# A selective scan: softplus finished in PSUM by VectorE, a fifth state buffer, and u stored and loaded in another way

### What is the reference?

```python
proj = x @ x_proj_w.T + x_proj_b                      # 256 -> 64 + 16 + 16
dt_r, Bm, C = jnp.split(proj, [64, 80], axis=-1)
dt = jax.nn.softplus(dt_r @ dt_proj_w.T + dt_proj_b)
A = -jnp.exp(A_log)
dA = jnp.exp(jnp.einsum('bld,dn->bldn', dt, A))
dBX = (dt * x)[..., None] * Bm[:, :, None, :]
# scan along l: h[l] = dA[l] * h[l-1] + dBX[l]   (written as log-steps)
y = jnp.einsum('bldn,bln->bld', h, C)
x = layernorm(x + y)
w_ternary = where(w > delta, 1, where(w < -delta, -1, 0)) # delta = 0.7 * mean(|w|)
x = layernorm(x + (x @ (w_ternary * alpha).T + bias))
```

### What was edited?

`w_z` is gone: w = 1 + e is written over z in PSUM (`misc[h]`) and the logarithm is taken there. The correction and the last sum are VectorE operations on PSUM (`less_v`, `dt_of`) in place of two GpSimd operations and one ScalarE pass per half. `states` has 5 buffers. The store of u's parts is issued from ScalarE's queue. `u_stack` is loaded by tiles of 128 rows and by parts, each part with all its copies in one DMA (12 per chunk for 16), and TensorE waits for the tile that it needs. The slots of some steps move.

```diff
@@ -46,6 +46,7 @@
 PLACES = 4
 ADD_PLACE = 2
 LAG = 3
+STATES = 5
 
 
 
...
@@ -121,7 +122,6 @@
         xt = [sb(f"xt{k}", [P, H, LC]) for k in range(2)]
         proj = sb("proj", [PROJ, LC])
         e_z = sb("e_z", [P, H, LC])
-        w_z = sb("w_z", [P, H, LC])
         dtt = [sb(f"dtt{k}", [P, H, LC]) for k in range(2)]
         a_first = [sb(f"a_first{k}", [P, H, N, NLS]) for k in range(2)]
         u_parts = [sb(f"u_parts{q}", [P, QT, PARTS, D], BF16) for q in range(2)]
...
@@ -131,12 +131,12 @@
         b_diag = [sb(f"b_diag{k}", [P, NBL, BL, N], BF16) for k in range(2)]
         c_all = sb("c_all", [P, NG, NLS, G, LS])
         decay = [sb(f"decay{g}", [P, NLS, G, LS]) for g in range(STREAMS)]
-        states = [sb(f"states{k}", [P, G, LS]) for k in range(4)]
+        states = [sb(f"states{k}", [P, G, LS]) for k in range(STATES)]
         past = sb("past", [P, 2, G])
         carry = sb("carry", [P, STREAMS, G])
 
         xs = [sb(f"xs{k}", [P, LT, D]) for k in range(2)]
-        xnt = w_z[:, 1].rearrange("p (h l) -> p h l", h=H)
+        xnt = e_z[:, 1].rearrange("p (h l) -> p h l", h=H)
         stats = sb("stats", [P, LT, 6])
         mean_var = sb("mean_var", [P, LT, 2])
         mean_scaled = sb("mean_scaled", [P, LT])
...
@@ -207,19 +207,16 @@
                         between()
                     sp.dma_start(b_diag[c % 2][l:P:BL, :, l, :], src[l]).then_inc(S["b_in"], 16)
 
-            def u_save(c, q):
-                sp.wait_ge(u3_ok[q], c + 1)
-                t0 = c * LT + q * QT
-                sp.dma_start(u_scr[t0:t0 + QT].rearrange("t c p d -> p (t c) d"),
-                             u_parts[q][:].rearrange("p t c d -> p (t c) d")).then_inc(u_out[q], 16)
-
-            def u_load(c, q):
-                sp.wait_ge(u_out[q], 16 * (c + 1))
-                t0 = c * LT + q * QT
-                src = u_scr[t0:t0 + QT].rearrange("t c (l k) d -> c l t (k d)", l=BL)
-                for p in range(PAIRS):
-                    sp.dma_start(u_stack[c % 2][p * BL:(p + 1) * BL, q * (NBL // 2):(q + 1) * (NBL // 2), :]
-                                 .rearrange("p (t k) d -> p t (k d)", t=QT), src[UPART[p]]).then_inc(u_in[q], 16)
+            def u_load(c, t):
+
+                if t % QT == 0:
+                    sp.wait_ge(u_out[t // QT], 16 * (c + 1))
+                for part in range(PARTS):
+                    first, copies = UPART.index(part), UPART.count(part)
+                    src = u_scr[c * LT + t, part].rearrange("(l k) d -> l (k d)", l=BL).unsqueeze(0)
+                    sp.dma_start(u_stack[c % 2][first * BL:(first + copies) * BL, t * (LS // BL):(t + 1) * (LS // BL), :]
+                                 .rearrange("p k d -> p (k d)"),
+                                 src.to_broadcast([copies, BL, LS // BL * D])).then_inc(u_in[t], 16)
 
             def store(c):
                 sp.wait_ge(S["xn_ok"], 4 * QT * (c + 1))
...
@@ -245,15 +242,15 @@
                 if s == 8 and exists(nxt):
                     c_load(nxt, 0, 0, "prod_ok", unit(i, 5) + 1)
                 if s == 9 and exists(nxt):
-                    u_save(nxt, 0)
-                    u_save(nxt, 1)
-                    u_load(nxt, 0)
+                    for t in range(QT):
+                        u_load(nxt, t)
                 if s == 9 and exists(i - 2):
                     store(i - 2)
                 if s == 11 and exists(nxt):
                     c_load(nxt, 0, 1, "prod_ok", unit(i, 9) + 1)
                     c_load(nxt, 0, 2, "prod_ok", None)
-                    u_load(nxt, 1)
+                    for t in range(QT, LT):
+                        u_load(nxt, t)
                 if s == 13 and exists(nxt):
                     c_load(nxt, 0, 3, "prod_ok", unit(i, 11) + 1)
                 if s == 13 and exists(i):
...
@@ -310,21 +305,6 @@
             nc.gpsimd.affine_select(out=ident[:], in_=ident[:], compare_op=ALU.not_equal, fill=1.0, base=0,
                                     pattern=[[-1, P]], channel_multiplier=1).then_inc(S["const_ok"], 1)
 
-            def minus_err(c, h):
-
-                n = 2 * c + h
-                pool.wait_ge(S["v_ok"], n + 1)
-                pool.wait_ge(S["t_ok"], n + 1)
-                d = dtt[c % 2][:, h, :]
-                nc.gpsimd.tensor_tensor(d, d, e_z[:, h, :], ALU.subtract).then_inc(S["q_ok"], 1)
-
-            def dt_of(c, h):
-                n = 2 * c + h
-                pool.wait_ge(S["ln_ok"], n + 1)
-                pool.wait_ge(S["q_ok"], n + 1)
-                d = dtt[c % 2][:, h, :]
-                nc.gpsimd.tensor_tensor(d, d, w_z[:, h, :], ALU.add).then_inc(S["dt_ok"], 1)
-
             def u_of(c, h):
                 n = 2 * c + h
                 pool.wait_ge(S["dt_ok"], n + 1)
...
@@ -342,12 +322,8 @@
                 last.then_inc(S["aarg_ok"], 1)
 
             def prep(c, k):
-                if k in (1, 4):
-                    minus_err(c, k // 4)
-                if k in (2, 5):
-                    dt_of(c, k // 5)
-                if k in (3, 6):
-                    u_of(c, k // 6)
+                if k in (4, 6):
+                    u_of(c, (k - 4) // 2)
                 if k == 7:
                     first_decays(c)
 
...
@@ -428,24 +404,21 @@
                 n = 2 * c + h
                 act.wait_ge(S["z_ps"], n + 1)
                 if c:
-                    act.wait_ge(S["q_ok"], n - 1)
+                    act.wait_ge(S["w_ok"], n - 1)
+                if h and c >= 3:
+                    act.wait_ge(S["ffn_ps"], 2 * (c - 3) + 2)
                 nc.scalar.activation(e_z[:, h, :], misc[h][:], ACT.Abs).then_inc(S["abs_z"], 1)
                 act.wait_ge(S["abs_z"], n + 1)
                 nc.scalar.activation(e_z[:, h, :], e_z[:, h, :], ACT.Exp, scale=-1.0).then_inc(S["exp_z"], 1)
-                if c:
-                    act.wait_ge(S["dt_ok"], n - 1)
-                if h and c >= 3:
-                    act.wait_ge(S["ffn_ps"], 2 * (c - 3) + 2)
-                act.wait_ge(S["exp_z"], n + 1)
-                nc.scalar.activation(w_z[:, h, :], e_z[:, h, :], ACT.Identity, bias=1.0).then_inc(S["w_ok"], 1)
-
-            def log_z(c, h):
-
-                n = 2 * c + h
-                act.wait_ge(S["w_ok"], n + 1)
-                act.wait_ge(S["t_ok"], n + 1)
-                nc.scalar.activation(e_z[:, h, :], w_z[:, h, :], ACT.Identity, bias=-1.0).then_inc(S["v_ok"], 1)
-                nc.scalar.activation(w_z[:, h, :], w_z[:, h, :], ACT.Ln).then_inc(S["ln_ok"], 1)
+
+            def w_of(c, h):
+
+                act.wait_ge(S["t_ok"], 2 * c + h + 1)
+                nc.scalar.activation(misc[h][:], e_z[:, h, :], ACT.Identity, bias=1.0).then_inc(S["w_ok"], 1)
+
+            def ln_of(c, h):
+                act.wait_ge(S["q_ok"], 2 * c + h + 1)
+                nc.scalar.activation(misc[h][:], misc[h][:], ACT.Ln).then_inc(S["ln_ok"], 1)
 
             def u_part(c, q, j, ready, count, done):
 
...
@@ -457,6 +430,12 @@
                         act.wait_ge(S["bias_set"], 16 * PARTS)
                 nc.scalar.activation(u_parts[q][:, :, j, :], misc[q][:].rearrange("p (t d) -> p t d", t=QT),
                                      ACT.Copy).then_inc(done, 1)
+
+            def u_save(c, q):
+                act.wait_ge(u3_ok[q], c + 1)
+                t0 = c * LT + q * QT
+                act.dma_start(u_scr[t0:t0 + QT].rearrange("t c p d -> p (t c) d"),
+                              u_parts[q][:].rearrange("p t c d -> p (t c) d")).then_inc(u_out[q], 16)
 
             def b_part(c, j, ready, count, done):
                 act.wait_ge(S[ready], count)
...
@@ -477,16 +456,17 @@
                     nc.scalar.activation(proj[:], misc[0][0:PROJ, :], ACT.Identity, bias=proj_bias[:]).then_inc(S["proj_ok"], 1)
                 if k == 0:
                     exp_z(c, 0)
-                if k == 1:
-                    log_z(c, 0)
+                if k in (1, 3):
+                    w_of(c, k // 3)
+                if k in (2, 4):
+                    ln_of(c, k // 4)
                 if k == 2:
                     exp_z(c, 1)
-                if k == 3:
+                if k == 4:
                     b_part(c, 0, "b_ps", c + 1, "b1_ok")
-                    log_z(c, 1)
-                if k == 4:
+                if k == 5:
                     b_part(c, 1, "brest_ps", 2 * c + 1, "b2_ok")
-                if k == 5:
+                if k == 6:
                     b_part(c, 2, "brest_ps", 2 * c + 2, "b3_ok")
                 if k == 8:
                     for q in range(2):
...
@@ -501,6 +481,8 @@
                 if k == 9:
                     for q in range(2):
                         u_part(c, q, 2, S["urest_ps"], 4 * c + q + 3, u3_ok[q])
+                    for q in range(2):
+                        u_save(c, q)
 
             def rstd_of(c, m):
                 ts = slice(m % 2 * QT, (m % 2 + 1) * QT)
...
@@ -591,10 +573,10 @@
                     dve.wait_ge(S["dbx_ok"], n + 1)
                 else:
```

(59 more changed lines are left out.)

### What does the profiler show before the change?

One profiled execution on the slowest core, in us unless ns is written; L12 is line 12 of the kernel. 1 busy time (PEld: TensorE's weight loads), 2 busy tenths in 40 slices (PEclk: granted clock), 3 DMA queues, 4 the chain that ended last, 5 costly groups with the idle time before them and its releaser, 6 DMA issues. The chain is left out here.

```text
span 936.6 us, 19707 instructions
## 1 busy us (share of the span) xinstructions
PE 725.6 (77%) x7170; PEld 604.2 (65%) x7170; DVE 730.1 (78%) x886; ACT 594.3 (63%) x1141; POOL 805.9 (86%) x808
## 2 busy tenths in 40 slices
PE   3357689697887969788696978879696977969685
PEld 1156577576766757676676767667575866757663
DVE  5048788888787878878787787878889887879982
ACT  4555666667675666767566676756667776665623
POOL 1159898999989899998989999898999999899881
PEclk8559999998999989999998999989999999999997
DMA  2595939495684929377492947749294875829301
GB/s 65 116 204 117 241 88 196 111 206 155 130 251 108 258 46 244 121 169 210 102 255 65 218 137 165 216 105 254 59 224 135 199 183 124 232 65 233 133 1 45
DMA packets 157059, 144.86 MB, mean 155 GB/s; under 512 B 85986, under 2 KB 128292, under 8 KB 156964
## 3 DMA queue, kind: packets, MB, share of 16 engines
q1 hardware_dynamic: 156964, 143.62, 62.3%
HBM read 119.98 MB, written 23.59 MB: 153 GB/s over the span
## 5 line engine op out<-in xcount | busy, mean ns | idle before, releaser
L596 DVE TENSOR_TENSOR_SCAN states<-decay,dbx 128x1024 f32<-128x1024 f32 x256 | 583.8, 2283 | 83.8 <-PE dbx L739 32.3
L404 POOL TENSOR_TENSOR states<-states,c_all 128x1024 f32<-128x1024 f32 x256 | 604.0, 2360 | 21.5 <-DVE states L596 1.6
L739 PE MATMUL dbx<-b_diag,u_stack 128*128 128x64 bf16 x4096 | 292.5, 255 | 109.8 <-DVE states L596 86.1
L739 PEld LDWEIGHTS dbx<-b_diag,u_stack 128*128 128x128 bf16 x4096 | 258.4, 127 | 165.2 <-DVE states L596 105.7
L422 ACT ACTIVATE decay<-dtt,a_neg 128x508 f32<-128x508 f32 x512 | 333.8, 706 | 0.0
L754 PE MATMUL y<-ident,states 128*128 128x128 f32 x2048 | 288.9, 287 | 9.1 <-DVE xs L618 9.0
L754 PEld LDWEIGHTS y<-ident,states 128*128 128x128 f32 x2048 | 242.1, 151 | 10.8 <-issue 10.1
L518 ACT ACTIVATE xs<-xs,shift,rstd 128x256 f32<-128x256 f32 x128 | 69.6, 591 | 49.0 <-POOL shift L362 48.9
L583 DVE TENSOR_TENSOR dbx<-dbx,past 128x8 f32<-128x8 f32 x240 | 39.1, 163 | 67.0 <-POOL past L376 33.5
L458 ACT ACTIVATE u_parts<-misc 128x512 bf16<-128x512 f32 x96 | 51.7, 584 | 52.5 <-PE misc L817 52.4
L376 POOL TENSOR_TENSOR past<-a_first,states 128x8 f32<-128x8 f32 x192 | 41.3, 215 | 42.2 <-DVE states L596 41.9
(11 more groups left out here) (62 smaller groups left out, 496.1 us busy)
## 6 DMA issues: line engine op xcount, KB each, us to landing
c_all<-c_scr SPq DMA_DIRECT2D x128, 512.0 KB, 8.3
u_stack<-u_scr SPq DMA_DIRECT2D x256, 128.0 KB, 7.2
u_scr<-u_parts SPq DMA_DIRECT2D x32, 384.0 KB, 3.7
xt<-in_x_t SPq DMA_DIRECT2D x16, 512.0 KB, 13.5
xs<-in_x SPq DMA_DIRECT2D x16, 512.0 KB, 12.6
out_y<-xs SPq DMA_DIRECT2D x16, 512.0 KB, 7.0
b_diag<-b_scr SPq DMA_DIRECT2D x256, 8.0 KB
b_scr<-b_parts SPq DMA_DIRECT2D x64, 32.0 KB, 1.9
```

Of the source, the lines that this page charges most:

```text
L404: nc.gpsimd.tensor_tensor(hs[:], hs[:], c_all[:, g // H, ls], ALU.mult).then_inc(S["prod_ok"], 1)
L596: nc.vector.tensor_tensor_scan(out=states[n % 4][:].rearrange("p g l -> p (g l)"), data0=decay[g][:, ls].rearrange("p g l -> p (g l)"), da ...
L739: last = nc.tensor.matmul(dbx[n % 2][:, b, :, k::LS // BL].rearrange("p g l -> p l g"), u_stack[c % 2][:, blk, h * P:(h + 1) * P], b_diag[ ...
```

### How long did it take before?

| | |
|---|---|
| median of 3 runs | 941.02 us (939.42 to 942.92) |
| profiled execution, its span | 938.4 us, 936.6 us |
| GpSimd busy | 805.9 us (86%) |
| VectorE busy | 730.1 us (78%) |
| TensorE busy | 725.6 us (77%) |
| ScalarE busy | 594.3 us (63%) |
| scans, L596, VectorE | 256 x 2283 ns |
| products with C, L404, GpSimd | 256 x 2360 ns |
| DMA queue q1 | 62.3% of 16 engines' span |

### Faster or slower?

New time over old: 1.349, so slower.

The changed kernel takes 1269.26 us (median of 4 runs, 1264.03 to 1273.41) against 940.26 us: a ratio of 1.349, 95% interval 1.3425 to 1.3554. The forecast was 915 us.

What follows compares the result with a forecast made beforehand. GpSimd paced the kernel before; VectorE was to pace it after, its idle time paying for new work. 64 us won against 49 spent, 15 net, plus 5 (head) and 6 (GpSimd stalls): about 26 off, 915 us, range 897 to 936.

Steps and rivals of the forecast that it cites:

- a term of 5 us for the head: Head, before the first scan: softplus pairs at 0.68 instead of 1.27 us, first u tile waited for alone; 5 us won.
- The other side named in the forecast: Softplus chain: VectorE stands 0.5 us at 64 places, 32 us more, dbx waits stay; about 950 us; slower given 0.07.
- The hand-overs: Softplus, VectorE to ScalarE: two more hand-overs per half, estimated to add 5 us.
- VectorE's new operations: Corrections of dt: 64 operations taken over from GpSimd, about 0.68 us each, adding 43.5 us of work.
- VectorE now sets the pace: Steady state: VectorE becomes the pacing engine, 774 us busy, where GpSimd falls to about 725.
- The wait for GpSimd's carry-in: VectorE's scans: the 33.5 us wait behind GpSimd's carry-in should nearly vanish, about 28 won.
- The wait for the transposes: VectorE behind the transposes of the states: a fifth buffer relieves the 31.4 us wait, about 24 won.
- The wait for dbx: VectorE, where TensorE sits in u's three-part split: 31.5 us wait; u comes earlier with GpSimd ahead, 12 won.
- The wait for the exponential: VectorE's 25.1 us wait for the exponential was to stay, with nothing won.
- the trade that was forecast: VectorE's idle time pays for its new work: 64 us won against 49 spent, 15 net.
- The 6 us counted for stalls of GpSimd: Removed waits overlap stalls of GpSimd that also go, counted as another 6 us won.

### Why was the prediction wrong?

The forecast was 26 us faster, 915 us. The kernel became 329 us slower.

**The main cause, and the step that failed.** The sum has the new loads of `u_stack` only as a gain: the first tile of u is waited for alone, inside a term of 5 us for the head (the start, before the first scan). What the new form of the loads would cost was put at nothing, without a reason. Each is written with its three (or two) copies as the slowest dimension of the source, and then runs on about 3 of the 16 DMA engines: in the head, where nearly only these loads run, the DMA share is 0.19 of 16 engines at 67 GB/s, where the old loads had 1.00 at 163 GB/s. These loads alone in the kernel before took 1267.87 us (one run), as much as the whole change. The same 12 loads with a slowest dimension of 48 or 32 rows, in the changed kernel, took 888.13 us; these again, with the slowest dimension made 3 or 2 by one unused row behind each part in DRAM and still without any replication, took 1271.77 us (one run). So it is the shape, not the replication, the size or the number. The Trainium skill, "DMA: Bandwidth & Descriptors", section "Rules for kernel authors", warns of this case, a leading broadcast of fewer than 16 copies, and asks for an outermost dimension that is a multiple of 16. The 1271.77 us kernel agrees with its rule, and has no broadcast.

**How it became 329 us.** TensorE waited 210.5 us for u (22.0 before). The larger wait was for a load that nobody changed: VectorE waited 292.9 us for `xs` (7.3 before), 19.5 us in each of 15 chunks. `xs` is issued behind the loads of u by SyncE. In one chunk, issuing the later loads of u took 1.9 us each (11.40 us for 6) instead of 0.6 us each (5.03 us for 8), and from the first load of u to the issued `xs` it took 27.3 us instead of 12.0. Then `xs` took 19.4 us to land instead of 12.6. That makes it 22 us later, for about 19 us more of waiting per chunk. A load that uses all engines also has to get through the few that are full; that reading fits both numbers, but it is argued, as no trace here shows a single DMA engine. By VectorE's list, the wait for `xs` grew by 286 us, that for dbx by 58 us and that for the linear layer by 29 us (9.9 to 38.6); the stalls that the change removed give part of it back. TensorE's mean granted clock fell with the waiting, from 0.931 to 0.790, and its busy time rose by 57 us (725.6 to 783.0). Putting the slowest dimension right, with nothing else taken back, brought the clock to 0.961, so its fall followed from the slow loads.

**The other side named in the forecast** was also wrong in kind: it feared the hand-overs between VectorE and ScalarE in the softplus, at 32 us, with no gain on the dbx waits, and gave about 950 us for both. Added to the forecast's own sum, 32 and 12 us give 959 us. The hand-overs cost 2.7 + 1.3 = 4.0 us, in the changed kernel as with the fast loads, against 5 us forecast.

**The rest of the sum, seen in the 888 us kernel.** This is the changed kernel with the slowest dimension put right, and B's copies in another order. Its waits of VectorE:

```profile
DVE dbx L565 <- PE dbx L737: 33.7, 35, 2.2
DVE states L578 <- PE dbx L737: 23.2, 1, 23.2
DVE states L578 <- ACT decay L398: 10.9, 15, 0.9
...
DVE xs L616 <- DMA xs<-in_x: 8.8, 7, 3.7
DVE dtt L589 <- ACT e_z L412: 6.7, 15, 4.2
...
DVE dtt L596 <- ACT misc L417: 2.7, 4, 0.7
DVE dtt L601 <- ACT misc L421: 1.3, 2, 0.6
DVE dbx L565 <- POOL past L352: 1.1, 4, 0.3
```

- VectorE's new operations took 681 and 678 ns each (684 forecast), 43.5 us in all, as forecast. The engine's busy time rose by only 31.1 us (730.1 to 761.2), as time in which two operations overlap counts once in it (all operations add up to 764 us before and 806 us now). VectorE now sets the pace: 601.10 of 660 us busy from 180 to 840 us, 91%. That step held.
- The wait for GpSimd's carry-in went from 33.5 to 1.1 us (28 of gain forecast, 32.4 measured).
- The wait for the transposes went from 31.4 us to nothing in the list (24 forecast). With the fast loads and four buffers, in the kernel before, it is still 30.7 us, so the loads did not remove it. That the fifth buffer alone does was not tried.
- The wait for dbx did not move: 31.5 to 33.7 us, where 12 were to be won. This step failed. The forecast had the place right, the split of u into three parts, but what TensorE waits for there is ScalarE's copy of a part between two steps of the split: 27.1 us in 16 waits before, 29.9 us in 16 waits now (the row below). In the kernel before, such a wait of 2.07 us ends at 403.92 us, and VectorE's next addition to dbx then stands for 2.11 us.

```profile
PE misc L772 <- ACT u_parts L431: 29.9, 16, 2.1
```

- The wait for the exponential was to stay and fell from 25.1 to 6.7 us. The sum wrongly took it as fixed: the diff puts `positive`, which waits for the exponential, one place later in VectorE's queue. With the old places and the fast loads it stays at 25.7 us. That the place alone does it was not tried.
- The head: 32.3 to 23.2 us, 9.1 won, 5 forecast. The fast loads alone in the kernel before make it 26.4 us, 5.9 of the 9.1.

Together 32.4 + 31.4 + 18.4 + 9.1 - 2.2 - 4.0 - 4.3 (decay, 6.6 to 10.9) - 1.5 (`xs`) = 79.3 us less waiting against 31.1 us more work: 48 us, and the span fell by 936.6 - 887.7 = 48.9 us. So the trade that was forecast, waits of VectorE against new work, holds with a size forecast too small, at 26 us, and with two of its terms wrong, dbx and the exponential; 18.4 us of the gain came from the second, by luck. The 6 us counted for stalls of GpSimd have no row of their own in the list. The gain needs more than the loads: the fast loads alone in the kernel before took 936.14 us, 0.7% under it, against 5.5% together with the rest of the change. Which part of the rest brings how much was not tried.

**A second step that was missed.** The forecast counted the waiting by tiles only in the head. In the changed kernel, the form of the loads matters in every chunk, even when they run on all engines. With the old 16 loads by halves it took 954.06 us, 1.7% over the kernel before, with 60.9 us of TensorE's waiting for u. With thirty-two loads of one copy, waited for by tiles, it took 936.99 us: TensorE waited 24.0 us for u, but SyncE issued for 16.7 us in a chunk, and VectorE waited 53.8 us for `xs` behind it. Only the 12 large loads by tiles had both short, 10.0 and 8.8 us. The order in which B's copies stand also differs in that last kernel, and what it contributes was not tried apart. Neither was the store issued from ScalarE's queue; all three contain it.

### What carries over to other kernels?

Before rewriting a DMA with fewer, larger transfers, write down the slowest dimension of both sides as the instruction carries it, and keep it a multiple of 16: here 48, 32 and 16 were fast, 3 and 2 slow. Then look at the DMA share where the transfer runs alone (0.19 here, or 3 of 16). Where a set of copies is needed, permuting which operand holds which copy can turn a replicated read into one long dimension: that was worth 381 us here (1269.26 to 888.13). And judge a load also by what stands behind it in its queue: both the wait caused by slow loads (292.9 us) and that caused by many (53.8 us) appeared at `xs`, which was not edited.

### What did the runs show of the hardware that was not expected?

- One unused row of 512 bytes between parts in DRAM, which keeps the rows from being one dimension of the source, turned 888 us into 1272 us, with the same bytes, number of DMAs and destinations.
- Behind loads on few engines, the issue of what follows in the queue was slower: 1.21 us for `xs`, 0.43 us behind the old loads.
- A low DMA share can hide a limit in the DMA: q1 fell from 62.3% to 35.5% of 16 engines' span (39.1% with the store's queue) while VectorE and TensorE came to wait 292.9 and 210.5 us for DMAs.
